# A three-stage graph network kernel of loops is rewritten as four unrolled stages, with another order of work in each

## The chip, the cores and the metric

The kernel runs on one core of a Trainium2 chip. The metric is the time of one execution in microseconds of the device. The core has five engines with instruction streams of their own: PE (TensorE: matmuls and transposes), DVE (VectorE), ACT (ScalarE), POOL (GpSimd) and SP (SyncE). They run side by side and wait for one another on semaphores. Here POOL issues all the transfers whose rows are picked by an index (gathers and scatters), and SP nearly all the plain ones.

## The reference, cut to what matters

`_layernorm` is a layer norm without weights. There are 100000 nodes of 64 features (x) and 50000 edges; `dst` is sorted, so the edges of one target node are neighbours.

```python
h = jnp.maximum(_layernorm(x), 0.0)
def _gcn_conv(x, src, dst, W, b, n):
    return jax.ops.segment_sum((x @ W)[src], dst, num_segments=n) + b
x = x + _gcn_conv(relu(_gcn_conv(h, src, dst, W1, b1, n)), src, dst, W2, b2, n)   # two hops
h = jnp.maximum(_layernorm(x), 0.0)
m = jnp.concatenate([h[dst], h[src], edge_attr @ W_e + b_e], -1) @ W_pre + b_pre  # messages
# per target node: degree, mean, min, max, std of m over its edges; three scalers by log degree
agg = jnp.concatenate([mean, mn, mx, std], -1)
out = jnp.concatenate([h, agg, agg * (log_deg / avg_log), agg * (avg_log / log_deg)], -1)
x = x + (out @ W_post + b_post) @ W_lin + b_lin
```

## The kernel before

The edges are cut into 98 groups of 512 (`GROUP`), four to a partition in 128 partitions, and each step works on one group. Everything with an index goes 128 rows at a time, so a group takes four indirect transfers of each kind: `gather` (L599) and `scatter` (L603) on POOL issue 1960 in all, 1568 gathers and 392 scatters. Since `dst` is sorted, a sum over a target's edges is a running scan along the 512 edges of a group (DVE, `tensor_tensor_scan`); the last edge of a segment carries the result, and only that edge's row is scattered to `out` (the others have an index out of bounds). A node that has edges gets a slot, the place of its last edge; the rows of a hop (`hop1`, `hop2`) lie in DRAM by slot.

There are three stages, each a loop over the groups written with `turns`: nine or thirteen steps in a row, then a hardware loop of four steps a round (`SLOTS` = 4 buffers), then the rest.

Stage 1 (`step1` on POOL and PE, `grow` on DVE). Gather x[src] (`x8`), layer norm, transpose, scan (`scan12`, L1181), product with W1 (`hop_product`), save to hop1. Beside it the dense part of all nodes (`dense_product`, `dense12` L1188) and the gather of x[dst] (`ends`, two of the four per group). DVE also writes two one-hots per tile of 128 edges (`one_hots`, L1205 and L1206), from which PE counts the edges of each node (`count`), and PE adds four matmuls for nothing (`keep_warm`). The indices come back from DRAM per group (`rec_d`).

Stage 2 (`step2`). A table of slots is on hand. Per group DVE writes one-hots of the source (`one_hots_src`, L1216), PE looks the slots up (`look_up`, 32 matmuls), DVE picks them out (`find`, L1231), POOL gathers hop1 rows by them and the other two tiles of x[dst]. Then scan and product with W2 as in stage 1. The slots go out to DRAM.

Stage 3 (`step3`). Gather hop2 by slot, add it to x (both ends, `x2`), layer norm (`moments`: sums L1159, centred L1161, sums of squares L1167), `cat` and `hd` (L1396, L1398), transposes on PE into catT and hdT (copied by ACT, L1018 and L1023), messages, ACT makes the inputs of two scans (L994, L995, L999), DVE scans sums and squares (L1347) and extremes (L1356), PE turns the sums back (`back`), ACT scales to means and squares them (`scaled`, L973, L977), DVE subtracts (`spread`, L1334, L1336), ACT takes the root (L981), PE transposes (`spread_transposes`), ACT copies (L987), PE multiplies (`finals`, 16 matmuls into the one PSUM buffer pF) and DVE combines (`final`, L1367 to L1373). The lags are SCAN = 1, SPREAD = 2, FINISH = 3 and SCATTER = 5 groups: in one step DVE runs the sums, centred, `spread` of the group two back, `scan_sums`, sums of squares, `scan_extremes`, `cat`, `hd`, and `final` of the group three back; PE runs `finals` (three back), `spread_transposes`, the transposes of this group, `back` and the messages; ACT runs `sums_in`, the square, `extremes_in`, the roots, `spread_out`, catT, `scaled` and hdT.

Every engine works through its list in the order written. `need` and `wait_ge` are waits, `mm` (L687) the helper that records matmuls.

Of the kernel before, what the change touches and what calls it, by code (L numbers as in the profile page):

```python
# [11 lines left out]
TILES = 4  # L35
GROUP = TILES * P
GROUPS = -(-E // GROUP)
SLOTS = 4
LAST = divmod(GROUPS - 1, SLOTS)
HALF = TILES // 2  # L40

RESULT = 2
SAVE, STORE = 2, 5


FOUND, GATHER, GROW = 1, 2, 3


SCAN, SPREAD, FINISH, SCATTER = 1, 2, 3, 5
EP = GROUPS * GROUP  # L50
TAIL = (E - (GROUPS - 1) * GROUP) // TILES
DTAIL = (N - (2 * GROUPS - 1) * GROUP) // TILES
DEFAULT = EP
FAR = 1 << 20
LOW = -3.0e38


CHUNKS = 4
WIDE = -(-N // (P * CHUNKS))
COLS = CHUNKS * WIDE  # L60
BANK = COLS // 2
WARM = 4
EPS = 1e-5
SYNC_WEIGHTS = 14
BINS = 32
assert GROUPS % SLOTS == 2 and 0 < DTAIL <= P and (E - (GROUPS - 1) * GROUP) % TILES == 0


def need(eng, sem, value):

    if not isinstance(value, int) or value > 0:
        eng.wait_ge(sem, value)  # L72
# [7 lines left out]
class Order:  # L80


    def __init__(self, eng, sem, n, start=0):
        self.eng, self.sem, self.n, self.start = eng, sem, n, start

    def begin(self, turn):
        self.base, self.k = turn * self.n + self.start, 0

    def link(self, ins):
        ins.then_inc(self.sem, 1)  # L90
        self.k += 1
        self.eng.wait_ge(self.sem, self.base + self.k)

    def end(self):
        assert self.k == self.n, (self.k, self.n)


def turns(eng, step, first=SLOTS + 1, last=1):

    for g in range(first):
        step(*divmod(g, SLOTS))
    start, at = divmod(first, SLOTS)
    rounds = (GROUPS - first - last) // SLOTS
    with eng.Fori(start, start + rounds) as i:
        for s in range(at, at + SLOTS):
            step(i + s // SLOTS if s >= SLOTS else i, s % SLOTS)
    for g in range(first + rounds * SLOTS, GROUPS):  # L110
        step(*divmod(g, SLOTS))


def before(i, s, n=1):

    back = -((s - n) // SLOTS)
    if isinstance(i, int) and i < back:
        return None
    return (i - back if back else i), (s - n) % SLOTS


def following(i, s):

    if isinstance(i, int) and (i, s) == LAST:
        return None
    return (i, s + 1) if s + 1 < SLOTS else (i + 1, 0)


def after_last(stage, lag):

    for g in range(GROUPS - lag, GROUPS):
        stage(*divmod(g, SLOTS))


def late(i, s):


    return isinstance(i, int) and SLOTS * i + s >= GROUPS - SLOTS


def uses(s):

    return len(range(s, GROUPS, SLOTS))


def gnn(nc, x, src, dst, edge_attr, W1, b1, W2, b2, deg_hist, W_e, b_e, W_pre, b_pre,
        W_post, b_post, W_lin, b_lin, out):
    with ExitStack() as ctx:
        def sb(name, shape, dt=F32):
            return ctx.enter_context(nc.sbuf_tensor(name, shape, dt))  # L150

# [3 lines left out]
        def each_slot(name):  # L155
            return [sem(f"{name}_{s}") for s in range(SLOTS)]
# [5 lines left out]
        xboth_d = nc.dram_tensor("xboth_d", (GROUPS * P, 2 * TILES * D), F32).ap()  # L162
        slots_d = nc.dram_tensor("slots_d", (EP, 1), I32).ap()
        masks_d = nc.dram_tensor("masks_d", (1, 2 * EP), BF16).ap()
        sidx_d = nc.dram_tensor("sidx_d", (EP, 1), I32).ap()

        rec_d = nc.dram_tensor("rec_d", (EP, 5), I32).ap()
        low512_d = nc.dram_tensor("low512_d", (1, EP), F16).ap()
        frec_d = nc.dram_tensor("frec_d", (EP, 3), F32).ap()


        R = GROUPS
        big = [sb(f"big{n}", [P, GROUP]) for n in range(12)]
        cnt, whole, deg, logd, rlogd, keep, same_next = (t[0:R, :] for t in big[0:7])
        dsti, nexti, previ, srci = (t[0:R, :].bitcast(I32) for t in big[8:12])
        masks_b = sb("masks_b", [R, 2, GROUP], BF16)
        ones = sb("ones", [P, COLS])
        sidx_all = sb("sidx_all", [R, GROUP], I32)
        part_i = sb("part_i", [R, GROUP], I32)
        rec_all = sb("rec_all", [R, GROUP, 5], I32)  # L180
        low512_all = sb("low512_all", [R, GROUP], F16)
        frec_all = sb("frec_all", [R, GROUP, 3])
        ends = sb("ends", [1, 2, P])
        first_idx = sb("first_idx", [P, 2, SLOTS, TILES], I32)
        carry = sb("carry", [1, R + 1])
        carry_col = sb("carry_col", [R, 1])
        upper = sb("upper", [P, P])
        iota_hi = sb("iota_hi", [P, COLS], F16)
        row_of = sb("row_of", [P, CHUNKS])
        hot_lo = [sb(f"hot_lo{k}", [P, P], F16) for k in range(TILES)]  # L190
        hot_hi = [sb(f"hot_hi{k}", [P, COLS], F16) for k in range(TILES)]
        hot = [sb(f"hot{s}", [P, CHUNKS, GROUP], F16) for s in range(2)]
        slot_f = sb("slot_f", [P, TILES])
        table_hi = sb("table_hi", [P, CHUNKS, WIDE], F16)
        table_lo = sb("table_lo", [P, CHUNKS, WIDE], F16)
# [4 lines left out]

# [41 lines left out]

        ps = ctx.enter_context(nc.psum_tensor("ps", [P, 8, 512], F32))

        s_init = sem("constants_set")
        s_ident0 = sem("identity_cleared")
        s_ident = sem("identity_set")
        s_first = sem("first_ends_loaded")
        s_ld = sem("edges_loaded")
        s_wld = sem("weights_loaded")  # L250
        s_iota = sem("positions_set")
        s_dv = sem("setup_vector")
        s_pe = sem("setup_products")
        s_ac = sem("setup_scalar")
        s_rec = sem("records_stored")
        s_tab = sem("slot_table")
        s_tabpe = sem("slot_sums")
        s_def = sem("defaults_stored")
        s_wrow = sem("weight_rows_moved")
        s_wready = sem("weights_ready")  # L260
        s_recready = sem("records_ready")
        s_fready = sem("degree_records_ready")


        L = []
        for layer in (1, 2):
            n = lambda t: f"{t}{layer}"
            b = {}
            b["rec"] = [sb(n(f"rec{s}_"), [P, TILES, 5], I32) for s in range(SLOTS)]
            b["xd"] = [sb(n(f"xd{s}_"), [P, HALF, D]) for s in range(SLOTS)]  # L270
            if layer == 2:
                b["slots"] = [sb(n(f"slots{s}_"), [P, TILES], I32) for s in range(SLOTS)]
                b["low512"] = [sb(n(f"low512{s}_"), [P, GROUP], F16) for s in range(SLOTS)]
# [13 lines left out]
            for t in ("idx_loaded", "inputs_loaded", "rows_gathered", "ends_gathered",  # L287
                      "rows_saved", "hop_stored", "dense_stored"):
                b[t] = each_slot(n(t + "_l"))
# [1145 lines left out]
```

## Time and profile before

| | us |
|---|---|
| time before, median of 3 runs | 2779.81 (2774.86 to 2781.89) |
| span of the profiled execution | 3568.2 |
| busy PE, DVE, ACT, POOL in that span | 2534.4, 2048.9, 1250.9, 2030.2 |
| POOL: gathers of hop rows / of x rows / scatters | 784 / 784 / 392 |
| matrix clock granted, stages 1, 2, 3 (of 1) | 0.74, 0.76, 0.83 |

The profiled execution is 788 us longer than the timed ones, so not every stall in it belongs to the kernel. A line of a timeline is the start, the length, the engine, the source line and the operation; in brackets is the idle time of that engine just before it and what ended it ("issue" where nothing that is seen held the engine, "remote" where an event from outside the view did). A line of grouped instructions gives count, busy time, the mean length in ns, and the idle time ahead of the group.

### The profile page before, as it was taken

The page shows a single profiled execution, that of the slowest core. Times are in us where ns is not written, and L with a number is a line of the kernel's source. Part 1 is how long each engine was busy: PE and PEld are TensorE (multiplying, and loading weights), DVE is VectorE, ACT ScalarE, POOL GpSimd, SP SyncE. Part 2 cuts the span into 40 slices and gives each one's busy share as a digit, 9 for nine tenths or more (in the row PEclk, how much of TensorE's full clock was granted, in tenths as well). Part 3 has the DMA queues.
Part 4 walks back from the last instruction along what each step waited for, and adds up shares of the span by engine and source line. Part 5 has one row for each costly group of instructions (what it writes and reads, how often), then busy time and mean ns, then how long its engine had stood idle before and what let it go on. Part 6 is the DMA issues. An engine that isn't in the chain of part 4 may idle for free.

```text
span 3568.2 us, 58667 instructions
## 1 busy us (share of the span) xinstructions
PE 2534.4 (71%) x13974; PEld 2159.8 (61%) x13974; DVE 2048.9 (57%) x5194; ACT 1250.9 (35%) x4516; POOL 2030.2 (57%) x1970
## 2 busy tenths in 40 slices
PE   3666666666666777777777778577777777777776
PEld 2444444454445777776777777556666666666665
DVE  5555555455556655555555555566666566666664
ACT  2333333333332222222222222454544454544443
POOL 4555555555654555555555555566666666666664
PEclk9767777768777777777777777688888888887888
DMA  2222222223323334343334343533333333333331
GB/s 76 78 73 75 78 77 78 75 80 80 83 75 77 71 78 77 77 77 77 77 77 76 75 77 87 105 73 79 80 77 76 78 80 75 79 75 79 79 79 32
DMA packets 402891, 274.25 MB, mean 77 GB/s; under 512 B 195179, under 2 KB 350976, under 8 KB 402749
## 3 DMA queue, kind: packets, MB, share of 16 engines
q1 hardware_dynamic: 338296, 211.75, 21.2%
q0 software_dynamic: 62720, 61.61, 12.6%
q10 hardware_dynamic: 1830, 0.38, 0.1%
q8 instruction: 17, 0.28, 0.0%
q14 instruction: 28, 0.22, 0.0%
HBM read 184.08 MB, written 92.13 MB: 77 GB/s over the span
## 4 chain that ended last, share of the span: by engine, by line
another core or an unknown queue 29%; DVE 21%; issue 20%; PE 16%; ACT 7%; SPq 4%; DVEq 1%; DMA 1%; ACTq 0%; POOL 0%; POOLq 0%
PE ps L687 12%; DVE ps L1231 3%; DVE S L1181 3%; DVE hot L1216 2%; DVE st L1159 2%; ACT sq L917 2%; DVE hot_hi L1206 2%; DVE big L1347 1%; ACT ms L973 1%; PE ps L857 1%; PE ps L870 1%; DVE st L1167 1%; DVE hot_lo L1205 1%; DVEq L72 1%
## 5 line engine op out<-in xcount | busy, mean ns | idle before, releaser
L599 POOL DMA_INDIRECT x<-hop,slots x784 | 790.1, 1008 | 685.9 <-DVE slots L1235 401.4
L917 ACT ACTIVATE sq<-xc 128x64 f32<-128x64 f32 x1176 | 284.2, 243 | 1248.4 <-DVE xc L1161 1069.5
L599 POOL DMA_INDIRECT x<-in_x_dram,rec x376 | 375.0, 997 | 435.9 <-DMA rec<-rec_d 305.8
L603 POOL DMA_INDIRECT out_dram<-z,sidx x392 | 450.2, 1149 | 281.0 <-DVE z L1373 155.5
L687 PE MATMUL ps<-table_hi,hot 128*128 128x196 f16 x1568 | 453.7, 337 | 196.5 <-DVE slots L1235 185.0
L687 PE MATMUL ps<-w,S 65*128 65x64 f32 x1568 | 393.1, 405 | 272.9 <-ACT z L941 218.9
L687 PEld LDWEIGHTS ps<-w,S 65*128 65x128 f32 x1568 | 383.9, 328 | 307.0 <-issue 283.7
L687 PE MATMUL ps<-table_lo,hot 128*128 128x196 f16 x1568 | 452.4, 337 | 3.5 <-issue 3.5
L599 POOL DMA_INDIRECT xd<-in_x_dram,rec x376 | 380.4, 1012 | 115.0 <-issue 114.7
L1231 DVE SCALAR_TENSOR_TENSOR ps<-iota_hi,rec,ps 128x196 f32<-128x196 f16 x392 | 141.5, 422 | 445.9 <-remote 431.9
L687 PEld LDWEIGHTS ps<-table_hi,hot 128*128 128x128 f16 x1568 | 220.0, 140 | 235.0 <-issue 177.8
L1188 DVE TENSOR_TENSOR o<-ps,x 128x256 f32<-128x256 f32 x196 | 79.8, 407 | 453.5 <-remote 386.0
L687 PE MATMUL ps<-w_dense,dT 65*128 65x64 f32 x1568 | 242.7, 294 | 49.2 <-issue 48.8
L687 PE MATMUL ps<-hot_hi,hot_lo 128*128 128x392 f16 x784 | 218.4, 407 | 74.5 <-DVE hot_hi L1206 49.5
L687 PEld LDWEIGHTS ps<-f_xn,big 128*128 128x128 f32 x784 | 225.4, 321 | 65.9 <-issue 56.9
L687 PEld LDWEIGHTS ps<-w_dense,dT 65*128 65x128 f32 x1568 | 231.6, 220 | 49.2 <-issue 45.7
L687 PE MATMUL ps<-f_xn,big 128*128 128x192 f32 x784 | 256.0, 411 | 4.5 <-DVE z L1373 2.6
L1181 DVE TENSOR_TENSOR_SCAN S<-kp,S,hT 64x512 f32<-64x512 bf16 x194 | 248.8, 1282 | 4.2 <-ACT hT L958 4.1
L687 PE MATMUL ps<-big,wcat 128*128 128x512 f32 x196 | 145.6, 834 | 147.8 <-ACT big L1018 83.3
L687 PE MATMUL ps<-f_h,S 65*128 65x192 f32 x784 | 233.8, 382 | 0.8 <-issue 0.7
L687 PEld LDWEIGHTS ps<-table_lo,hot 128*128 128x128 f16 x1568 | 218.1, 139 | 19.3 <-issue 4.5
L917 ACT ACTIVATION_READ_ACCUMULATOR sq<-xc 128x1 f32 x1176 | 219.2, 186 | 0.0
(201 smaller groups left out, 5013.7 us busy)
## 6 DMA issues: line engine op xcount, KB each, us to landing
hop<-z SPq DMA_DIRECT2D x196, 128.0 KB
x<-xboth_d SPq DMA_DIRECT2D x98, 256.0 KB
masks<-masks_d SPq DMA_DIRECT2D x98, 256.0 KB
x<-in_x_dram SPq DMA_DIRECT2D x195, 128.0 KB
out_dram<-o SPq DMA_DIRECT2D x195, 128.0 KB
kp<-masks_d SPq DMA_DIRECT2D x196, 64.0 KB
xboth_d<-x SPq DMA_DIRECT2D x98, 128.0 KB
xboth_d<-xd SPq DMA_DIRECT2D x196, 64.0 KB
```

Source lines behind the costliest of these rows:

```text
L72: eng.wait_ge(sem, value)
L599: pool.indirect_dma_start(dest, None, table, bass.IndirectOffsetOnAxis(ap=index.bitcast(U32), axis=0)).then_inc(done, 16)
L603: pool.indirect_dma_start(table, bass.IndirectOffsetOnAxis(ap=index.bitcast(U32), axis=0), source, None, bounds_check=N - 1, oob_is_err=Fa ...
L687: return M(o, l, r, start=start, stop=stop)
L857: ins = T(pR[:, k * P:(k + 1) * P], c["r1"][s % 2][:, k:GROUP:TILES], ident[:, :])
L917: ins = A(b["sq"][:, k, :], b["xc"][:, k, :], ACT.Square, accum_out=b["st"][:, 1, k:k + 1])
L1159: o.link(V.tensor_reduce(b["st"][:, 0, lo:hi], rows, AX, ALU.add))
L1181: V.tensor_tensor_scan(b["S"][s % 2][0:D, :], b["keep"][s][:, :], b["hT"][s % 2][:, :], state, ALU.mult, ALU.add).then_inc(b["scanned"], 1)
L1188: V.tensor_tensor(b["o"][s][:, :, :], b["pO"][:, 0:TILES * D].rearrange("p (k f) -> p k f", f=D), b["x8"][s][:, TILES:2 * TILES, :], ALU.a ...
L1206: V.tensor_scalar(hot_hi[k][:, :], iota_hi[:, :], b["rec"][s][:, k, 3:4].bitcast(F32), None, ALU.is_equal).then_inc(b["hot_ready"], 1)
L1216: ins = V.tensor_scalar(hot[s % 2][:, ch, :], q["low512"][s][:, :], row_of[:, ch:ch + 1], None, ALU.is_equal)
L1231: pick = V.scalar_tensor_tensor(pFound[:, k, 0:WIDE], iota_hi[:, 0:WIDE], q["rec"][s][:, k, 4:5].bitcast(F32), pFound[:, k, 0:WIDE], ALU.i ...
```

## The change

All loops are unrolled, and the work is put into four stages. Transfers by SP hold four groups at once (`BATCH` = 4). Indices, slots and degree factors stay in SBUF; the DRAM copies `rec_d`, `slots_d`, `frec_d` and `sidx_d` are gone. The number of indirect transfers is the same, 1960 (368 + 392 + 16 + 392 + 8 + 392 + 392), and so is that of the scans.

Stage 0 (new): POOL gathers 23 of the 25 batches of x[dst] (`ends`, 368 gathers). Beside it DVE writes the counting one-hots and PE counts; the slots of all nodes are worked out, and `augment` writes x again with the slot as a 65th column (`xaug_d`: 49 loads of 512 KB and 49 stores of 532 KB on ACT's queue). POOL waits for all those stores. Stage 1: 392 gathers (`sources`) of 65-column rows, so each brings its slot along; no look-up is left. Stage 2: 392 gathers of hop1 (`hops`). The remaining 16 and 8 gathers of x[dst] stand behind stages 1 and 2. Stage 3: gathers of hop2 (`own`) and scatters eight groups behind (`results`).

Gone are `look_up` with `one_hots_src` and `find`, `keep_warm`, and in `finals` the identity matmul that added x2 (a DVE add into t0 stands for it). The squares of stages 1 and 2, up to eight small ACT instructions with accumulators per group, become one ACT square and one DVE reduction. In stage 3 the lags change (sums, extremes and `back` two groups behind, means and spread three, finals five) and so does the order on PE, ACT and DVE:

```diff
-            def ends(b, i, s, at):
-
-                for k in range(HALF):
-                    index = first_idx[:, 1, s, at + k:at + k + 1] if isinstance(i, int) and i == 0 else (
-                        b["rec"][s][:, at + k, 1:2])
-                    gather(b["xd"][s][:, k, :], x, index, b["ends_gathered"][s])
...
+            def ends(n):
+                need(pool, xd_stored[n % 3], 16 * (n // 3))
+                if n == 0:
+                    pool.wait_ge(s_first, 16)
+                if n == 1:
+                    pool.wait_ge(s_keys, 1)
+                settle(pool)
+                for t in range(groups_in(n) * TILES):
+                    g, k = divmod(t, TILES)
+                    index = first_idx[:, g, k:k + 1] if n == 0 else dst_i[:, k, BATCH * n + g:BATCH * n + g + 1]
+                    gather(xdrow[n % 3][:, t, :], x, index, xd_gathered[n % 3])
+
+            def sources(g):
+                b, q = divmod(g, BATCH)
+                if b >= XS_N:
+                    pool.wait_ge(xs_stored[b % XS_N], 16 * (b // XS_N))
+                    pool.wait_ge(rows_read, BATCH * (b - XS_N) + q + 1)
+                settle(pool)
+                for k in range(TILES):
+                    gather(XS[b % XS_N][:, q * TILES + k, :], xaug_d, src_i[:, k, g:g + 1], xs_gathered[b % XS_N][q])
...
+            for n in range(EARLY):
+                ends(n)
+            pool.wait_ge(s_cols, 1)
+            for n in range(NXA):
+                pool.wait_ge(xa_stored[n], 16 * len(range(n, NB, NXA)))
+            for g in range(G):
+                sources(g)
+            ends(EARLY)
+            for n in range(2):
+                pool.wait_ge(hop_stored[n], 16 * len(range(n, EB, 2)))
...
+            def results(g):
+                pool.wait_ge(out_ready, g + 1)
                 settle(pool)
                 for k in range(TILES):
-                    gather(q["x8"][s][:, k, :], hop1, q["slots"][s][:, k:k + 1], q["rows_gathered"][s])
-
...
-            def look_up(i, s):
-
-                g = SLOTS * i + s
...
-            def keep_warm():
-
-                for _ in range(WARM):
-                    mm(ps[:, 7, :], iota_hi[:, 0:P], iota_hi[:, 0:GROUP])
...
-            def finals(i, s):
...
-                need(pe, c["out_ready"], g)
-                for k in range(TILES):
-                    mm(pF[:, k, 0:3 * D], c["r2"][s][:, k:GROUP:TILES], f_xn[:, :], stop=False)
-                    mm(pF[:, k, 0:D], ident[:, :], c["x2"][s][:, TILES + k, :], start=False, stop=False)
-                    mm(pF[:, k, 0:3 * D], c["hdT"][s][:, k * P:(k + 1) * P], f_h[:, :], start=False, stop=False)
-                    ins = mm(pF[:, k, 0:3 * D], c["msT"][:, k * P:(k + 1) * P], f_ms[:, :], start=False)
-                ins.then_inc(c["final_done"], 1)
...
+            def finals(j):
+                pe.wait_ge(msT_ready, j + 1)
+                need(pe, final_order, 2 * j)
+                for k in range(TILES):
+                    mm(pF[:, k, 0:3 * D], r2[j % R2_N][:, k:GROUP:TILES], f_xn[:, :], stop=False)
+                    mm(pF[:, k, 0:3 * D], hdT[j % R2_N][:, k * P:(k + 1) * P], f_h[:, :], start=False, stop=False)
+                    ins = mm(pF[:, k, 0:3 * D], msT[j % 2][:, k * P:(k + 1) * P], f_ms[:, :], start=False)
+                ins.then_inc(final_done, 1)
...
+            def inputs(j):
...
+            for i in range(G + 5):
+                if i >= 5:
+                    finals(i - 5)
+                if 1 <= i <= G:
+                    inputs(i - 1)
+                if 2 <= i < G + 2:
+                    back(i - 2)
+                if 1 <= i <= G:
+                    messages(i - 1)
+                if 3 <= i < G + 3:
+                    spread(i - 3)
...
+            def inputs(j):
...
+            def means_out(j):
...
+                need(act, var_ready, j - 1)
+                A(m2[j % 2][:, :, :], ms[j % 2][:, :, 0:D], ACT.Square).then_inc(moments_read, 1)
...
+            for i in range(G + 5):
+                if 2 <= i < G + 2:
+                    sums(i - 2)
+                if 4 <= i < G + 4:
+                    spread_out(i - 4)
+                if 1 <= i <= G:
+                    inputs(i - 1)
+                if i < G:
+                    square3(i)
+                if 2 <= i < G + 2:
+                    extremes(i - 2)
+                if 3 <= i < G + 3:
+                    means_out(i - 3)
+                if i < G:
+                    root3(i)
+                if 3 <= i < G + 3:
+                    spread_root(i - 3)
...
+                V.tensor_scalar(hot_lo[k][:, :], iota_hi[:, 0:P], lo_t[:, k, g:g + 1], None, ALU.is_equal)
+                V.tensor_scalar(hot_hi[k][:, :], iota_hi[:, :], hi_t[:, k, g:g + 1], None, ALU.is_equal).then_inc(s_hot, 1)
...
+            def augment(b):
...
+                    V.tensor_copy(xa[b % NXA][0:rows, :, 0:D], xl[n % NXL][0:rows, :, :]).then_inc(s_copied, 1)
+                V.tensor_copy(xa[b % NXA][0:rows, :, D:W],
+                              slot_t[0:rows, b * BT:(b + 1) * BT].rearrange("p (k o) -> p k o", o=1)).then_inc(s_slot, 1)
...
+            def spread_in(j):
+                dve.wait_ge(moments_read, j + 1)
+                V.tensor_tensor(m2[j % 2][:, :, :], ms[j % 2][:, :, D:2 * D], m2[j % 2][:, :, :],
+                                ALU.subtract).then_inc(var_in, 1)
...
+            def final(j):
+                dve.wait_ge(final_done, j + 1)
...
+                V.tensor_tensor(t1[:, :, :], pF[:, :, 2 * D:3 * D],
+                                frec[:, 2, :, j:j + 1].to_broadcast([P, TILES, D]), ALU.mult).then_inc(final_order, 1)
+                V.tensor_tensor(t0[:, :, :], pF[:, :, 0:D], x2[j % X2_N][:, TILES:, :], ALU.add)
+                dve.wait_ge(final_order, 2 * j + 1)
+                for k in range(TILES):
+                    ins = V.scalar_tensor_tensor(t2[:, k, :], pF[:, k, D:2 * D], frec[:, 1, k, j:j + 1],
+                                                 t1[:, k, :], ALU.mult, ALU.add)
+                ins.then_inc(final_order, 1)
+                dve.wait_ge(final_order, 2 * j + 2)
+                need(dve, out_stored3[j % O_N], 64 * (j // O_N))
+                V.tensor_tensor(o_rows[j % O_N], t0[:, :, :], t2[:, :, :], ALU.add).then_inc(out_ready, 1)
...
+            for i in range(G + 6):
+                if i < G:
+                    both_ends(i)
+                if 1 <= i <= G:
+                    inverse3(i - 1)
+                if i < G:
+                    row_sums3(i)
+                if 1 <= i <= G:
+                    normal3(i - 1)
+                if i < G:
+                    centred3(i)
+                if 2 <= i < G + 2:
+                    scan_sums(i - 2)
+                if 3 <= i < G + 3:
+                    spread_in(i - 3)
+                if i < G:
+                    sums_of_squares3(i)
+                if 3 <= i < G + 3:
+                    spread(i - 3)
+                if 2 <= i < G + 2:
+                    scan_extremes(i - 2)
+                if i >= 5 and i < G + 5:
+                    final(i - 5)
```

## Rows read from the trace of the kernel before

**Rows 1.** Grouped instructions of POOL: the hop gathers and the scatters.

```profile
L599 POOL DMA_INDIRECT x<-hop,slots x784 | 790.1, 1008 | 685.9 <-DVE slots L1235 401.4 <-issue 207.0 <-DMA slots<-slots_d 63.3
L603 POOL DMA_INDIRECT out_dram<-z,sidx x392 | 450.2, 1149 | 281.0 <-DVE z L1373 155.5 <-issue 124.2 <-DMA slots<-slots_d 1.2
```

**Rows 2.** POOL's timeline in stage 3, the first gathers of two steps in succession.

```profile
2308.37 0.99 POOL L599 DMA_INDIRECT x<-hop,slots  x1 [0.30 <-issue]
...
2318.81 0.99 POOL L599 DMA_INDIRECT x<-hop,slots  x1 [0.30 <-issue]
```

**Rows 3.** ACT and POOL timelines in stage 1, at a stall.

```profile
610.55 0.59 ACT L958 ACTIVATE hT<-ps 64x512 f32<-64x512 f32 x1 [9.36 <-remote]
...
606.17 0.94 POOL L599 DMA_INDIRECT xd<-in_x_dram,rec  x1 [0.30 <-issue]
```

**Rows 4.** POOL's timeline: the three long waits at the start of a stage.

```profile
62.16 0.95 POOL L599 DMA_INDIRECT x<-in_x_dram,rec  x1 [25.50 <-DMA rec<-rec_d]
...
1146.72 1.09 POOL L599 DMA_INDIRECT x<-hop,slots  x1 [30.92 <-DVE slots L1235]
...
2240.87 0.94 POOL L599 DMA_INDIRECT x<-hop,slots  x1 [12.70 <-DMA hop<-z]
```

**Rows 5.** Page: the counting matmuls, and the queue of plain transfers (packets, MB, share).

```profile
q1 hardware_dynamic: 338296, 211.75, 21.2%
...
L687 PE MATMUL ps<-hot_hi,hot_lo 128*128 128x392 f16 x784 | 218.4, 407 | 74.5 <-DVE hot_hi L1206 49.5
```

**Rows 6.** DVE and POOL timelines: a one-hot beside a gather, then a scan beside one.

```profile
600.07 0.41 DVE L1206 TENSOR_SCALAR hot_hi<-iota_hi,rec 128x784 f16<-128x784 f16 x1
...
599.92 0.95 POOL L599 DMA_INDIRECT xd<-in_x_dram,rec  x1 [0.30 <-issue]
...
2718.34 1.28 DVE L1347 TENSOR_TENSOR_SCAN big<-masks,big 128x512 f32<-128x512 bf16 x1 [1.00 <-ACT big L995]
...
2718.75 1.65 POOL L599 DMA_INDIRECT x<-hop,slots  x1 [0.30 <-issue]
```

**Rows 7.** Grouped instructions of DVE in stage 3, shapes kept apart.

```profile
L1356 DVE TENSOR_TENSOR_SCAN big<-masks,big 128x512 f32<-128x512 bf16 x98 | 124.7, 1273 | 0.0
...
L1167 DVE TENSOR_REDUCE st<-sq 128x8 f32<-128x512 f32 x98 | 64.6, 659 | 0.7 <-issue 0.7
...
L1334 DVE TENSOR_TENSOR z<-ms,z 128x256 f32<-128x256 f32 x98 | 41.4, 422 | 133.6 <-ACT z L977 105.9 <-issue 27.3
...
L1336 DVE TENSOR_SCALAR o<-z 128x256 f32<-128x256 f32 x98 | 31.0, 316 | 3.4
```

**Rows 8.** DVE's timeline in stage 3: the four multiply-adds of one `final`.

```profile
2722.75 0.86 DVE L1370 SCALAR_TENSOR_TENSOR z<-ps,frec,z 128x64 f32<-128x64 f32 x4
```

**Rows 9.** ACT's timeline in stage 3: five operations of one step.

```profile
2714.97 1.14 ACT L973 ACTIVATE ms<-ps,frec 128x128 f32<-128x128 f32 x4 [4.01 <-remote]
2716.14 0.42 ACT L977 ACTIVATE z<-ms 128x256 f32<-128x256 f32 x1
2716.47 0.57 ACT L1023 ACTIVATE S<-ps 64x512 f32<-64x512 f32 x1
...
2718.33 0.63 ACT L927 ACTIVATE sq<-xc 128x512 f32<-128x512 f32 x1
2718.99 0.78 ACT L999 ACTIVATE big<-ps,sbias,sign 128x512 f32<-128x512 f32 x1
```

**Rows 10.** PE's timeline in stage 3: transposes, then finals, then transposes again.

```profile
2700.05 0.66 PE L870 MATMUL ps<-ident,cat 128*128 128x128 f32 x4 [0.79 <-issue]
...
2712.87 0.85 PE L687 MATMUL ps<-f_xn,big 128*128 128x192 f32 x2
...
2714.99 0.63 PE L687 MATMUL ps<-f_xn,big 128*128 128x192 f32 x2
...
2716.32 0.63 PE L687 MATMUL ps<-f_xn,big 128*128 128x192 f32 x2
...
2722.62 1.09 PE L870 MATMUL ps<-ident,cat 128*128 128x128 f32 x4 [1.84 <-DVE hd L1398]
```

More of the change, by code:

```diff
@@ L77, in settle, with __init__, __call__ @@
     eng.nop(nofuse=True)
[L80 to L89, printed above, removed]
+class Link:
+    def __init__(self, eng, sem):
+        self.eng, self.sem, self.k = eng, sem, 0
+    def __call__(self, ins):
         ins.then_inc(self.sem, 1)
         self.k += 1
[L92 to L143, printed above, removed]
+        self.eng.wait_ge(self.sem, self.k)
+class Room:
+    def __init__(self, nc, at, end):
+        self.nc, self.at, self.end = nc, at, end
+    def __call__(self, name, shape, dt=F32):
+        size = BYTES[dt]
+        for n in shape[1:]:
+            size *= n
+        t = self.nc.alloc_sbuf_tensor_at(name, shape, dt, offset=self.at)
+        self.at += -(-size // 32) * 32
+        assert self.at <= self.end, (name, self.at, self.end)
+        return t
 def gnn(nc, x, src, dst, edge_attr, W1, b1, W2, b2, deg_hist, W_e, b_e, W_pre, b_pre,
@@ new lines, in gnn @@
+        iota_hi = a4("iota_hi", [P, COLS], F16)
+        counts = a4("counts", [P, COLS])
+        filled = a4("filled", [P, COLS])
+        within = a4("within", [P, COLS])
+        not_first = a4("not_first", [P, COLS])
+        slot_t = a4("slot_t", [P, COLS])
+        upper = a4("upper", [P, P])
+        ones = a4("ones", [P, GROUP])
+        rsum, rank_b, base0, base1, base2 = (a4(f"rank{n}", [P, NB]) for n in range(5))
+        ends = a4("ends", [1, 2, P])
+        carry = a4("carry", [1, R + 1])
@@ L661, in out3, with own @@
+            for n in range(2):
+                pool.wait_ge(hop_stored[n], 16 * EB)
+            def own(g):
+                if g >= Y_N:
+                    pool.wait_ge(summed, g - Y_N + 1)
                 settle(pool)
                 for k in range(TILES):
[L663 to L667 removed]
+                    gather(Y[g % Y_N][:, k, :], hop2, slots_i[:, g, k:k + 1], hop2_gathered[g % Y_N])
@@ new lines, in _, with square3 @@
+            for I in range(STEPS + 4):
+                if I < STEPS:
+                    square(I)
+                if I >= 4 and I != G + 3:
+                    hop_rows(I - 4)
+                if I == G + 2:
+                    hop_rows(G - 1)
+                if 2 <= I < STEPS + 2:
+                    evacuate(I - 2)
+                if I < STEPS:
+                    root(I)
+            def square3(i):
+                act.wait_ge(rows_read3, i + 1)
+                need(act, sumsq_ready3, i - 1)
+                A(sq3[i % 2][:, :, :], xc3[i % 2][:, :, :], ACT.Square).then_inc(squared3, 1)
```

1692 lines of the change are left out of this document (769 added, 923 removed).

## The prediction

> **What bounds the kernel now.** I read the page first, then the grouped instructions of POOL, then single timelines where POOL stood still, and last stage 3 engine by engine. The busy shares mislead: PE is the busiest engine, and POOL is busy for only 2030 of 3568 us, yet POOL sets the time of the timed runs. In the grouped view a gather takes 1.008 us and a scatter 1.149 us [rows 1]; in the timeline 0.30 us lies between any two of them, in which POOL waits for nothing that is seen [rows 2]. So POOL needs 1568 x 1.308 + 392 x 1.449 = 2051 + 568 = 2619 us to issue its 1960 transfers. The median is 2780, so 161 us are left for every start, hand-over and drain; the three long waits between stages alone are 25.5, 30.9 and 12.7 us [rows 4]. Hence POOL is close to back to back wherever the timed kernel is in a stage. Where the profile is longer than the timed runs, ACT stands for 9.36 us with an end "remote" while POOL goes on issuing [rows 3]: those stalls I take to be the profiler's. So I use lengths of instructions from the profile, and not its stalls; sums go against the 2780, not against the span of 3568.
>
> In stage 3 one step of POOL is 4 x 1.308 + 4 x 1.449 = 11.0 us; two steps in succession were 10.44 us apart [rows 2]. Every loop between the other engines that closes in less than that is hidden.
>
> **What the change removes from POOL: nothing.** There are 1960 transfers before and after, and rows of 65 columns in place of 64 are the same issue. The look-up, `find`, `keep_warm` and the DRAM copies lie beside POOL. What can be gained is a part of the 161 us: the wait for `rec` [rows 4], the 30.9 us in which the first slots are looked up, and waits on `slots_d` (63.3 + 1.2 us of the profile's idle [rows 1]). What can be lost is the cover: a loop that gets longer than POOL's step.
>
> **Stage 0.** 16 gathers with the first indices, then a wait for the transposed keys: at about 35 us, bounded by the 27 us at which POOL has finished these 16 and the 62 us of the old path through DRAM [rows 4]. Then 352 x 1.308 = 460, so POOL ends at 495 us. Beside it, counting: 218 us of PE in 392 tiles [rows 5], so 0.56 us per tile, and it ends near 255. Then the copy of x with slots: 25.1 MB in and 26.1 MB out. The plain queue moved 211.75 MB in 21.2% of 3568 us [rows 5], about 280 GB/s, so 51.2 MB take 183 us; with the table that ends near 450, hidden behind the gathers. At half that rate it would end near 630 and cost 135; I take it at nothing and keep that for the range.
>
> Do the one-hots slow the gathers that they run beside? A gather that ran beside a one-hot took 0.95 us, as one alone, while a gather beside a scan took 1.65 [rows 6]. So I put nothing for the one-hots and leave the scans' toll as it is (392 scans before and after, inside the means of rows 1). The Trainium skill ("SBUF — State Buffer", section "Who interferes with whom") says otherwise: copy, cast and tensor_scalar can take the port pair that VectorE shares with GpSimd, which then blocks, descriptor writing included. The row here doesn't agree; what the rule would make of the time is the third rival below.
>
> **Stages 1 and 2.** POOL per step: 4 x 1.308 = 5.2 us. DVE per step: six 128x256 operations at 0.42 [rows 7], the normalisation of 512 columns taken as 0.66 and the sums of squares at 0.66 [rows 7], a scan at 1.28 [rows 6], 0.3 for the small ones: 5.4. These two are level, so I take 5.7 for stage 1 and 5.6 for stage 2 (bounds 5.2 and 6.3, 98 steps each: minus 90 to plus 125 us in all). Stage 1 then ends at 495 + 559 = 1054. The hand-over holds three steps of lag and a store of four groups, in part behind the 16 gathers kept for it: 18 us against the 12.7 of the old one [rows 4]. Stage 2 ends at 1054 + 18 + 549 = 1621, and stage 3 begins at 1636 after 15 more.
>
> Before, two stages held the same 1176 gathers plus 392 more: up to here the new kernel is about level with the old one. Stage 3 decides.
>
> **Stage 3, the new loop.** I followed what each wait of the new order needs until it came back to its start. `final` of group i-6 is the last thing in DVE's step. pF is one buffer, so PE's `finals`(i-5), first in PE's step, wait for that `final`. PE's transposes (`inputs`(i-1)) stand behind those finals. ACT's step has catT and hdT of (i-1) ahead of the square of i, `extremes`(i-2) and `means_out`(i-3). DVE's `spread_in`(i-3), in the middle of its step, waits for that `means_out`, and behind it are sums of squares, `spread`, `scan_extremes` and `final`(i-5). That is one loop, run once per step:
> - finals: 12 matmuls. A k took 1.33 us with the identity matmul (2714.99 to 2716.32 in [rows 10]); by columns 576 of 640 stay, so 1.20, and 4.8 for four. The first k of a batch took 2.12 [rows 10], so 1.91 without the identity. I take one slow k and three fast: 5.5. Bounds 4.8 and 7.6.
> - eight transposes: 2 x 0.66 = 1.3 fast, 2 x 1.09 = 2.2 slow [rows 10]. I take 1.3. catT's copy lies beside the second half.
> - ACT: hdT 0.57, square 0.63, extremes 0.78, four means 1.14, their square 0.42 [rows 9]: 3.5.
> - DVE: subtraction 0.42, sums of squares 0.66, clamp 0.32, scan 1.27 [rows 7], t1 and t0 0.42 each (the shape of the subtraction), four multiply-adds 0.86 [rows 8]: 4.4.
> - hand-overs: no row prices one; I take 0.4 for all, bounds -0.7 (the operations of rows 9 overlap by up to 0.1 us each) and 0.4.
>
> 5.5 + 1.3 + 3.5 + 4.4 + 0.4 = 15.1 us per step. Bounds 13.3 and 18.1. In the old order `spread`(i-2) used moments of ACT's step before, and ACT's hdT had no successor in the same step, so no such loop went through all three engines; POOL's 11.0 covered what there was. New against old: 15.1 - 11.0 = 4.1 us, 98 times.
>
> POOL's gathers run ahead by up to 12 groups and then wait for `summed`; behind that wait on POOL stand the scatters, eight groups back, which have lain ready. So POOL idles, and what is late next is the loop itself.
>
> 98 x 15.1 = 1480, 45 for the fill (three steps), 10 for the last scatters: 1636 + 1480 + 55 = 3171, say 3170. With 13.3 and 18.1 it is 2994 and 3465; with stages 0 to 2 as bounded somewhat more on either side.
>
> **The rivals.**
> - POOL stays last in stage 3. The loop would have to close in less than POOL's 11.0 us; break-even with the old 2780 is (2780 - 1691) / 98 = 11.1 us. For it: instructions may be shorter where nothing is recorded, and I have the loop from code and not from a trace. Against it: 4 us in 15 would have to be missing. Then the sum is POOL's: 2619 + 6 (head) + 8 (keys) + 10 (stores) + 18 + 15 + 45 + 10 = 2731, range 2690 to 2800, faster by some 2%.
> - The loop binds and the matrix clock stays low in it, since PE then has pauses in each step: transposes took 1.09 us after a pause and 0.66 in a busy stretch [rows 10]. All of finals and transposes slow: 18.1 us, 3465. This is the upper end of my own forecast, and slower than before.
> - One-hots hold POOL up in stage 0. Worked out as a mechanism: 392 tiles, each with one wide one-hot at 0.41 us [rows 6] and a narrow one of at most as much, so 160 to 320 us more POOL time in stage 0, and 3330 to 3490 in the sum. The gather at 0.95 us [rows 6] speaks against it. By the rule of the skill quoted above this is what would be seen.
>
> **How the numbers follow.** The loop binds, fast or mixed clock: 0.66. The loop binds at the low clock: 0.07. One-hots block: 0.03. POOL stays last: 0.24, of which 0.04 come out within 0.3% of the old time and 0.20 faster. A difference under about 0.3% can't be told from none here. Faster 0.20, same 0.04, slower 0.76. The predicted time is the likeliest case's, 3170, with its own range 2960 to 3400. The range that is to hold the time 8 times in 10 must reach to POOL's case: 2720 to 3420.
>
> **What would show it.** Right, if in stage 3 of the new trace a step is 13 to 18 us, POOL waits for `summed` or for results in every step, and the chain goes finals, transposes, hdT, means, `spread_in`, `final`. Wrong, if POOL is back to back in stage 3, with steps near 11 us. Stage 0 is right if POOL goes without a wait from about 35 to 495 us with gathers at 1.0 us; stages 1 and 2 if their steps are 5.2 to 6.3. The weakest number is the 15.1: it has about 4 us to spare, and stands on a loop that no row of the old trace shows as a whole.

## The result and the profile after

The changed kernel takes 3013.21 us (median of four, 3006.38 to 3015.28), the kernel before beside it 2777.34: a ratio of 1.0835, interval 1.0815 to 1.0854. It is slower by 236 us, where 390 were forecast (3170). Its profiled execution took 3012.3 us, as long as the others, so this profile is not stretched as the one before was.

The time goes nearly as the sum laid it out, stage by stage. On the page, POOL's grouped instructions (busy us, mean ns of one, idle time ahead of them and what ended it):

```profile
L518 POOL DMA_INDIRECT out_dram<-xdrow,sidx_i x392 | 418.3, 1067 | 450.1 <-DVE xdrow L1264 356.8
L514 POOL DMA_INDIRECT XS<-xaug_d,src_i x392 | 427.4, 1090 | 119.5 <-issue 118.6
L514 POOL DMA_INDIRECT Y<-hop,slots_i x392 | 379.6, 968 | 163.9 <-issue 119.8
L514 POOL DMA_INDIRECT XS<-hop,slots_i x392 | 394.0, 1005 | 123.9 <-issue 117.9
L514 POOL DMA_INDIRECT xdrow<-in_x_dram,dst_i x376 | 376.4, 1001 | 126.3 <-issue 114.3
```

Inside stages 0, 1 and 2 there is nothing but the 0.30 us between two transfers ("issue"); POOL waits only at the starts of stages (12, 5 and 44 us). In stage 3 the scatters wait for 357 us in all for DVE's last addition of a result. A gather costs 0.97 to 1.09 us (1.01 in [rows 1]) and a scatter 1.07 (1.15).

| | forecast, us | trace of after, us |
|---|---|---|
| first gather with transposed keys | 35 | 35.8 |
| end of stage 0 | 495 | 494.4 |
| end of stage 1 (last source gather) | 1054 | 1041.3 |
| first hop gather | 1072 | 1067.7 |
| end of stage 2 (last hop gather) | 1621 | 1580.9 |
| start of stage 3 | 1636 | 1635.3 |
| from the start of stage 3 to the end | 1535 | 1377.0 |
| of this, POOL's first gather to its last scatter | | 1367.9 |
| one step of stage 3 | 15.1 | 13.65 |

One step of stage 3, in the timelines of DVE, PE, ACT and POOL (in this order; over most of the stage it repeats every 13.65 us to the hundredth):

```profile
2205.86 0.85 DVE L1259 SCALAR_TENSOR_TENSOR t<-ps,frec,t 128x64 f32<-128x64 f32 x4
...
2216.53 0.43 DVE L1241 TENSOR_TENSOR m<-ms,m 128x256 f32<-128x256 f32 x1 [5.51 <-ACT m L883]
...
2219.51 0.85 DVE L1259 SCALAR_TENSOR_TENSOR t<-ps,frec,t 128x64 f32<-128x64 f32 x4
...
2206.85 1.00 PE L599 MATMUL ps<-f_xn,r 128*128 128x192 f32 x2 [0.20 <-DVE t L1259]
...
2211.66 0.49 PE L599 MATMUL ps<-f_ms,msT 128*128 128x192 f32 x2
2211.99 0.60 PE L726 MATMUL ps<-ident,cat 128*128 128x128 f32 x4
...
2212.62 0.60 ACT L869 ACTIVATE catT<-ps 128x512 f32<-128x512 f32 x1 [4.79 <-PE ps L726]
2213.12 0.58 ACT L873 ACTIVATE hdT<-ps 64x512 f32<-64x512 f32 x1
2213.72 0.63 ACT L848 ACTIVATE sq<-xc 128x512 f32<-128x512 f32 x1
2214.26 0.76 ACT L863 ACTIVATE u<-ps,sbias,sign 128x512 f32<-128x512 f32 x1
2214.92 1.13 ACT L879 ACTIVATE ms<-ps,frec 128x128 f32<-128x128 f32 x4
2216.08 0.42 ACT L883 ACTIVATE m<-ms 128x256 f32<-128x256 f32 x1
...
2208.04 1.00 POOL L518 DMA_INDIRECT out_dram<-xdrow,sidx_i  x1 [3.38 <-DVE xdrow L1264]
```

This is the loop of the prediction, link by link, each operation starting within 0.2 us of the end of the one before it. `final`'s multiply-adds end (2206.71), PE's finals start (2206.85), transposes follow (2211.99), ACT copies catT and hdT, squares, makes the inputs of the extremes and the means, DVE's `spread_in` has waited 5.51 us for those means (2216.53), and the next multiply-adds end at 2220.36. POOL stands idle for 3.38 us in each step.

### The profile page after: what moved, and what is told of

Its sections match the earlier page's. It is cut to its first block, busy times and chain, and to the rows that moved or that the text cites. A ratio compares the mean times of both kernels' runs of the same rounds, so it can differ in the third digit from the quotient of the medians.

```text
span 3012.3 us, 34434 instructions
## 1 busy us (share of the span) xinstructions
PE 2202.5 (73%) x9690; PEld 1807.4 (60%) x9690; DVE 1849.1 (61%) x4699; ACT 1039.1 (34%) x2360; POOL 2012.9 (67%) x1969
## 4 chain that ended last, share of the span: by engine, by line
PE 34%; POOL 24%; issue 16%; DVE 11%; ACT 8%; DMA 6%; SPq 2%; DVEq 0%; POOLq 0%; ACTq 0%
PE ps L599 27%; POOL XS L514 12%; POOL xdrow L514 12%; DVE r L1235 4%; ACT ms L879 3%; DVE t L1259 3%; ACT u L863 2%; PE ps L680 2%; PE ps L682 2%; DMA kp<-masks_d 2%; DMA out_dram<-XD 2%; PE ps L726 2%; ACT m L883 1%; DVE t L1254 1%; DVE var L1247 1%
## 5 line engine op out<-in xcount | busy, mean ns | idle before, releaser
L518 POOL DMA_INDIRECT out_dram<-xdrow,sidx_i x392 | 418.3, 1067 | 450.1 <-DVE xdrow L1264 356.8
L514 POOL DMA_INDIRECT XS<-xaug_d,src_i x392 | 427.4, 1090 | 119.5 <-issue 118.6
L514 POOL DMA_INDIRECT Y<-hop,slots_i x392 | 379.6, 968 | 163.9 <-issue 119.8
L514 POOL DMA_INDIRECT XS<-hop,slots_i x392 | 394.0, 1005 | 123.9 <-issue 117.9
L514 POOL DMA_INDIRECT xdrow<-in_x_dram,dst_i x376 | 376.4, 1001 | 126.3 <-issue 114.3
L599 PE MATMUL ps<-w_dense,dT 65*128 65x64 f32 x1568 | 375.6, 421 | 3.4 <-ACT dT L830 3.4
L599 PE MATMUL ps<-f_xn,r 128*128 128x192 f32 x784 | 281.8, 446 | 22.4 <-DVE t L1259 22.4
L599 PEld LDWEIGHTS ps<-f_xn,r 128*128 128x128 f32 x784 | 212.7, 319 | 57.8 <-issue 55.2
L680 PE MATMUL ps<-ident,h 128*64 128x128 f32 x392 | 104.0, 421 | 179.2 <-issue 179.2
L599 PE MATMUL ps<-f_h,hdT 65*128 65x192 f32 x784 | 223.3, 371 | 0.0
L682 PE MATMUL ps<-ident,h 128*64 128x128 f32 x784 | 208.0, 421 | 0.0
```

The source lines that it names most:

```text
L514: pool.indirect_dma_start(dest, None, table, bass.IndirectOffsetOnAxis(ap=index.bitcast(U32), axis=0)).then_inc(done, 16)
L518: pool.indirect_dma_start(table, bass.IndirectOffsetOnAxis(ap=index.bitcast(U32), axis=0), source, None, bounds_check=N - 1, oob_is_err=Fa ...
L599: return M(o, l, r, start=start, stop=stop)
L680: T(pT[J % 2][0:D, k:GROUP:TILES], rows[:, k, :], ident[:, :])
L682: ins = T(pD[J % 2][0:D, k * P:(k + 1) * P], h8[J % 2][:, TILES + k, :], ident[:, :])
```

## The experiments

Which theory: **the loop** (DVE, PE, ACT, once per step) sets stage 3, and POOL has some 3 us to spare. Rivals: POOL, or PE's length and clock as such, set the step. Besides: why POOL waited 44 us between stages 2 and 3 where 15 were forecast, and whether stage 3 of the kernel before was really bound by POOL.

**One scatter in place of four, changed kernel** (a1_one_scatter).

```diff
-                for k in range(TILES):
+                for k in range(1):
                     scatter(out, sidx_i[:, k, g:g + 1], o_rows[g % O_N][:, k, :], out_stored3[g % O_N])
```

The waits that count the scattered rows go down with it (16 in place of 64).

> The changed kernel with one scatter per group in stage 3 in place of four (three quarters of the results are not written). Loop theory: POOL has 3 us to spare in each step of 13.65 us, so the steps keep their length and only the last scatters fall away: 3005 to 3015 us. POOL theory: 4 us less per step, 2620 us.

3010.99 us (one run); stage 3 is 1368.8 us long on POOL, against 1367.9. Taking 294 of 392 scatters away, some 400 us of POOL's time, changes nothing: POOL doesn't set stage 3 of the changed kernel. Single steps did change: 13.13, 13.13 and 14.70 us take turns in this trace, which is 13.65 on average. The traces with the loads apart and without the shared row (below) show such turns too with all scatters in place, so they don't come from the scatters.

**The same in the kernel before** (b1_one_scatter).

> The kernel before with one scatter per group in stage 3 in place of four (three quarters of the results are not written). If POOL bounded stage 3 of the kernel before (11.0 us per step), its step falls to 6.7 us and the next loop of the other engines, put at 9.3 to 9.8 us, is last: 120 to 170 us less, 2607 to 2657 us. If stage 3 was bound by another engine or a loop already, the time stays near 2777 us.

2583.32 us, 197 less (0.9289 of the kernel before, interval 0.927 to 0.9308). So there POOL did set stage 3, and the scatters' time shows in full until the next loop is last. This trace isn't stretched either, and up to stage 3 it is the kernel before. POOL's timeline at the two hand-overs, then DVE's `final` in stage 3, the second one four steps after the first:

```profile
847.31 1.10 POOL L599 DMA_INDIRECT x<-hop,slots  x1 [14.69 <-DVE slots L1235]
...
1637.58 0.94 POOL L599 DMA_INDIRECT x<-hop,slots  x1 [12.15 <-DMA hop<-z]
...
2205.13 0.42 DVE L1367 TENSOR_TENSOR z<-ps,frec 128x256 f32<-128x256 f32 x1
...
2241.83 0.42 DVE L1367 TENSOR_TENSOR z<-ps,frec 128x256 f32<-128x256 f32 x1
```

Stage 3 starts at 1637.6 us, and in the changed kernel at 1635.3: the new stages 0 to 2 and the old stages 1 and 2 are equally long in these two traces, as forecast ("about level"). The step without the scatters is 36.70 / 4 = 9.18 us, just under the 9.3 to 9.8 expected. The fall of 197 us is above the 120 to 170 expected, because POOL's step was longer than the 11.0 of the prediction, which took the mean gather of stages 2 and 3 together. In stage 3 alone (trace of before, from 2240 us on) a gather took 1.046 us:

```profile
L599 POOL DMA_INDIRECT x<-hop,slots x392 | 410.2, 1046 | 191.9 <-issue 114.6 <-DMA slots<-slots_d 63.3 <-DMA hop<-z 12.7
```

4 x (1.046 + 0.30) + 4 x (1.149 + 0.30) = 11.18 us, and 98 x (11.18 - 9.18) = 196.

**The means ahead of the copies, changed kernel** (e1_means_first).

```diff
                     spread_out(i - 4)
+                if 3 <= i < G + 3:
+                    means_out(i - 3)
                 if 1 <= i <= G:
                     inputs(i - 1)
...
                     extremes(i - 2)
-                if 3 <= i < G + 3:
-                    means_out(i - 3)
```

> The changed kernel with one move in ACT's order of stage 3: the means (means_out of i-3) come ahead of the copies of catT and hdT (inputs of i-1). Nothing else differs. Loop theory: spread_in no longer waits behind PE's finals. What is left is the same loop through the square: finals 5.1, transposes 1.1, hdT 0.6, square 0.6, then on DVE sums of squares, spread, scan, final to its multiply-adds 3.8, hand-overs 0.3: 11.5 us instead of 13.65. 98 x 2.15 = 211 us less: about 2800 us. Rival (PE's finals at the lower clock, or POOL, set the step as such): the order on ACT doesn't matter, 3013 us within 10.

2850.73 us (1.0289 of the kernel before, interval 1.0258 to 1.0319). A move of five ACT instructions per step, with no work taken away, is worth 162 us, though 50 less than expected. On POOL stage 3 is 1233.1 us long, 135 less; the rest is a shorter wait ahead of it (13.6 in place of 44 us, below). Timelines of DVE, then of PE:

```profile
2204.02 0.84 DVE L1259 SCALAR_TENSOR_TENSOR t<-ps,frec,t 128x64 f32<-128x64 f32 x4
...
2213.26 0.69 DVE L1204 TENSOR_REDUCE st<-sq 128x8 f32<-128x512 f32 x1 [3.77 <-ACT sq L848]
...
2216.06 0.84 DVE L1259 SCALAR_TENSOR_TENSOR t<-ps,frec,t 128x64 f32<-128x64 f32 x4
...
2205.01 0.76 PE L599 MATMUL ps<-f_xn,r 128*128 128x192 f32 x2 [1.58 <-DVE t L1259]
...
2206.72 0.77 PE L599 MATMUL ps<-f_h,hdT 65*128 65x192 f32 x2
2207.28 0.84 PE L599 MATMUL ps<-f_ms,msT 128*128 128x192 f32 x2
...
2211.01 0.60 PE L726 MATMUL ps<-ident,cat 128*128 128x128 f32 x4
```

As the theory has it, DVE's stall moved on from `spread_in` to the sums of squares, behind the square that still stands after the copies. Most steps are 12.04 us, not 11.5: the finals took 6.0 us (2205.01 to 2211.01) instead of 5.14, because in the middle of them pairs of passes went from 0.49 to 0.84 us, the lower clock. In about one step in five nearly all of the finals were that slow, and the step was 13.29; on average it is 12.30. So the clock is a part of the price, and the rival has that much right. But the step got shorter although the finals got longer: the order decides. The granted clock alone doesn't: from 1700 to 2600 us it was 0.83 here, and 0.84 in the trace of the changed order with its loads apart (e3_loads_apart, below), whose stage 3 was 1370.3 us long. The rows are e1, then e3 (busy us of PE, PEld, DVE, ACT, POOL, then granted clock, DMA share, GB/s):

```profile
1700.00:2600.00 900.00, 683.09 (x3069) 605.83 (x3070) 601.73 (x1397) 468.25 (x1029) 669.18 (x585) 0.83 0.33 84
```

```profile
1700.00:2600.00 900.00, 622.75 (x2772) 508.51 (x2772) 541.23 (x1254) 425.78 (x923) 581.62 (x528) 0.84 0.29 76
```

**The copies behind everything that DVE waits for** (e2_inputs_late).

```diff
-                if 1 <= i <= G:
-                    inputs(i - 1)
                 if i < G:
                     square3(i)
...
                     means_out(i - 3)
+                if 1 <= i <= G:
+                    inputs(i - 1)
```

> The changed kernel with ACT's copies of catT and hdT (inputs of i-1) moved behind the square, the extremes and the means of stage 3. Nothing else differs. Loop theory: no operation of DVE in the same step waits behind PE's finals any more, the loop final - finals - final is 5.1 + 1.7 = 6.8 us, and POOL is last again with 4 gathers and 4 scatters in 10.5 to 10.8 us: 98 x 2.9 = 285 us less, about 2730 us, below the 2777 of the kernel before. Rival (finals at the lower clock, or catT and messages a step later, set a new loop): 2850 us or more.

2700.34 us: 313 less than the changed kernel, and faster than the kernel before (0.974, interval 0.9713 to 0.9767). Of the 313 us, 288 are stage 3, as expected (285), and 29 the shorter wait ahead of it. Stage 3 is 1079.7 us, 11.02 per step, where POOL's 4 gathers and 4 scatters were put at 11.0. POOL's grouped instructions:

```profile
L514 POOL DMA_INDIRECT Y<-hop,slots_i x392 | 420.5, 1073 | 134.7 <-issue 119.9 <-DMA hop<-zb 14.9
L518 POOL DMA_INDIRECT out_dram<-xdrow,sidx_i x392 | 408.7, 1043 | 130.7 <-issue 117.9 <-DVE xdrow L1264 12.8
```

The scatters' wait for DVE fell from 357 to 13 us, and POOL is back to back. This is the case of the first rival in the prediction (POOL last, 2731), brought about: what the changed kernel lost hung on one place in one engine's list.

**The wait between stages 2 and 3.** In the trace of after the wait starts long before it is seen. The timelines of SP, DVE and POOL:

```profile
1243.93 2.52 SPq L389 DMA_DIRECT2D kp<-masks_d  x1
...
1289.29 1.28 DVE L1143 TENSOR_TENSOR_SCAN S<-kp,S,hT 64x512 f32<-64x512 bf16 x1 [31.17 <-issue]
...
1635.34 0.94 POOL L514 DMA_INDIRECT Y<-hop,slots_i  x1 [44.09 <-DMA hop<-zb]
```

In the middle of stage 2 SP loads what stage 3 needs first, sixteen loads within some 50 us. A mask load (kp) issued behind them took 45.3 us from its issue to landing; that is 1289.2 us, just ahead of the scan, so it is what kept DVE for 31 us. Over the time from 1300 to 1550 us the median of such loads was 9.3. The row of this load among the transfers issued from 1243 to 1246 us (size, us to landing):

```profile
kp<-masks_d SPq DMA_DIRECT2D x1, 256.0 KB, 45.3
```

POOL went on gathering, ahead of the others, so the delay was paid at the end of the stage, when POOL had to wait for hop rows still to be made. Two edits, one for each suspect: the burst of loads is put apart (e3_loads_apart, e3_again), or a node without edges gets the slot of the last edge at or before it, so that the gathers of hop rows no longer go to one default row (e4_no_shared_row).

```diff
                 if I == G + 24:
                     sp.wait_ge(s_done0, 1)
                     settle(sp)
-                    for b in range(2):
-                        load_masks3(b)
-                        load_edges3(b)
-                if I == G + 28:
+                if I in (G + 24, G + 32):
+                    load_masks3((I - G - 24) // 8)
+                if I in (G + 28, G + 36):
+                    load_edges3((I - G - 28) // 8)
+                if I == G + 44:
...
-                    for b in range(XB_N):
-                        load_batch3(b)
+                if I in (G + 44, G + 52, G + 60):
+                    load_batch3((I - G - 44) // 8)
```

> The changed kernel, with the loads of stage 3's first inputs, which SP issues in two bursts in stage 2 (2 mask loads, 8 edge loads, 6 row loads within 8 steps), put 4 to 8 steps apart over 36 steps. Question: the 44 us for which POOL waits between stages 2 and 3, where 15 were forecast; in the trace the mask load kp landed 35 us after its issue in the middle of the burst, and DVE stood 31 us ahead of a scan. Burst theory: the stall and with it 30 us go, about 2983 us. Rival (the transfer engines are full from the gathers of hop rows, burst or not): the stall comes later or in pieces, 3000 to 3015 us.

```diff
-            link(V.tensor_scalar(slot_t[:, :], within[:, :], float(DEFAULT), None, ALU.add))
+            link(V.tensor_scalar(slot_t[:, :], counts[:, :], float(DEFAULT), 0.0, ALU.add, ALU.max))
```

> The changed kernel with the slot of a node without edges changed: instead of the one default row, it gets the slot of the last edge at or before it, so that the gathers of hop rows are spread (61 in 100 sources have the default row; the results of the hops differ from the reference's by this). Shared-row theory for the transfer engines' load in stage 2 (share 0.8 to 0.98, software queue 61 to 69% against 14% in stage 1 for as many rows): the share falls under 0.5, the stall ahead of the scan goes, POOL waits about 15 instead of 44 us between stages 2 and 3: 2980 to 2990 us. Rival (it is the burst of loads): share and stall stay, 3013 us. In both cases stage 3 keeps its step of 13.65 us.

2979.17 us with the loads apart and 2968.66 without the shared row (11 less than expected, for POOL waits 4.7 us and not 15). But the variants e1 and e2, on the same chip as these two, waited only 14 to 15 us there with the loads in a burst, so there the two edits take only some 5 and 10 us off the wait. To see what an edit is worth where the wait is long, the changed kernel itself had to stand beside it on one chip:

> The changed kernel itself once more, beside the next runs on one chip. In its own trace POOL waited 44 us between stages 2 and 3 (with a stall of 31 us ahead of a scan); in two variants that touch only stage 3, run on another chip, the wait was 14 to 15 us. If the wait belongs to the kernel, it is 40 to 45 us again and the time 3010 to 3015; if it belongs to the chip or the run, it is about 15 us here and the time about 2985.

> The changed kernel with the loads of stage 3's first inputs 4 to 8 steps apart, on the same chip as the changed kernel. Burst theory: the wait between stages 2 and 3 is 10 us and the time 2970 to 2985 whatever the changed kernel shows here; if the changed kernel waits 44 us here, the difference is 30 us, and if it waits 15 us, 5 us. Rival (the full transfer engines alone): no difference between the two.

On this chip the changed kernel took 2996.97 us and waited 36 us; with the loads apart it took 2975.68 and waited 11. POOL's timeline in these two, then the row of the software queue, which carries POOL's gathers (packets, MB, share of the transfer engines' time), in stage 2 (1300 to 1550 us) of after, of e2 and without the shared row:

```profile
1625.62 0.94 POOL L514 DMA_INDIRECT Y<-hop,slots_i  x1 [36.29 <-DMA hop<-zb]
```

```profile
1599.30 0.95 POOL L515 DMA_INDIRECT Y<-hop,slots_i  x1 [11.13 <-DMA hop<-zb]
```

```profile
q0 software_dynamic: 6203, 6.37, 62.9%
```

```profile
q0 software_dynamic: 6245, 6.40, 41.5%
```

```profile
q0 software_dynamic: 6208, 6.37, 12.5%
```

The burst theory holds for 21 us, in a comparison on one chip. The shared row is what fills the transfer engines. With it the gathers' share was 41.5 to 67.2% in eight traces (41.5 to 57.5% on the chip of e4), and without it 12.5% for the same number of packets. No stall is left there, and POOL waits 4.7 us. Either edit takes the stall away, so it needed both; for the shared row this is seen only on a chip where the stall was 5 to 7 us (e1 and e2). How long the stall is (5 to 31 us in variants with the same stage 2) differs from run to run or chip to chip; why was not settled.

**Both edits** (f1_late_apart: the order of e2, the loads of e3).

> The changed kernel with both edits: ACT's copies of catT and hdT behind the means in stage 3, and the loads of stage 3's first inputs apart in stage 2. POOL should be last from end to end: head 36, stage 0 460, stages 1 and 2 547 + 21 + 515 + 10, hand-overs 15, stage 3 1075 to 1080, end 10: 2690 to 2697 us, 0 to 10 us under the edit of the order alone (2700), 3% under the kernel before.

2695.18 us: 0.9699 of the kernel before, interval 0.9674 to 0.9724, the lowest time of all. The edit of the loads adds little to that of the order, as expected: 5 us, between two chips, can't be told from nothing.

**More work for PE in stages 1 and 2** (w1_extra_matmuls).

```diff
                 need(pe, dense_ready, J - 1)
+                for _ in range(8):
+                    mm(pO[J % 2][:, 256:512], ident[:, :].bitcast(F16)[:, 0:P], ident[:, :].bitcast(F16))
```

> The changed kernel with eight more matmuls (fp16, 256 columns, results unused) ahead of each dense product in stages 1 and 2, where the granted clock was 0.50 although PE was busy for 88 to 94% of the time. If the added work lets the clock rise, PE's step falls from 5.15 to 4 us or less, POOL stays last, and the time is that of the changed kernel within 10 us or up to 30 us less. If the clock stays at 0.50, PE's step grows by about 1.7 us to 6.9, which is more than POOL's 5.2 to 5.6, and the time grows by 98 x 1.3 + 98 x 1.7 = 290 us.

3236.51 us, 240 more than the changed kernel on the same chip (2996.97), where 290 were expected; the clock stayed at 0.50, and a step of PE became 6.75 us long. PE's timeline in two steps of stage 1, of after and then with the extra matmuls:

```profile
801.84 1.06 PE L682 MATMUL ps<-ident,h 128*64 128x128 f32 x4
...
806.99 1.06 PE L682 MATMUL ps<-ident,h 128*64 128x128 f32 x4
```

```profile
1000.24 1.06 PE L682 MATMUL ps<-ident,h 128*64 128x128 f32 x4
...
1006.99 1.06 PE L682 MATMUL ps<-ident,h 128*64 128x128 f32 x4
```

So PE is level with POOL in the new stages 1 and 2: 5.15 us against 5.2 to 5.6.

## Why the prediction came out as it did

**POOL bounds the kernel before: right.** Shown by b1: three scatters less per step shorten the time by 197 us, and its stages are where the sum by transfers has them. Only the 11.0 us per step of stage 3 was a little short (11.18).

**Nothing is taken from POOL, and stages 0 to 2 are level: right, and the start of stage 3 to the microsecond by luck, since two errors cancel.** Stage 2 was put at 5.6 us per step, as DVE's 5.4 was taken to be level with POOL; it ran at POOL's 5.24 (513.2 us for 98), 36 us less. DVE was busy for only 3.3 us per step there; the engine that is level with POOL is PE, at the low clock (5.15), which the sum of these stages leaves out. The hand-over to stage 3 was put at 15 us; it was 54 from the last hop gather (10 of them eight more gathers, 44 the wait; in after_again the wait was 36). The term that failed is the hand-over: I priced SP's early loads for stage 3 at nothing and didn't name kp, which is queued behind them and which DVE waits for. Two smaller slips change nothing: the two old stages held the same 1176 gathers and not 392 more, and the copy of x is 25.7 MB and not 25.1.

**Stage 0: right.** Keys at 35.8 us, counting over at 245 us (255 forecast), the copy with slots hidden. The 164 gathers that ran beside counting (36 to 245 us) took 0.97 us on average, and the 189 behind it 1.02, where one alone took 0.94. That is 5 us beside the counting, so the one-hots did not hold POOL up. By the Trainium skill ("SBUF — State Buffer", section "Who interferes with whom") tensor_scalar can take the port pair that VectorE shares with GpSimd and block it; this trace shows no block of a size that matters.

**The loop in stage 3: right in its links, too long in its terms.** Each of its links stands in the trace, and e1 and e2 cut it on ACT, where the prediction put it. Its terms, forecast and measured: finals 5.5 and 5.14; transposes until hdT's copy starts 1.3 and 1.13; ACT 3.5 and 3.38; DVE 4.4 and 3.83; hand-overs 0.4 and 0.17. The sum is 15.1 and 13.65. The most mis-sized term is the overlap. The lengths of DVE's and ACT's operations were right (4.33 and 3.52 in the trace), but operations on one engine start before the end of the one ahead, by about 0.1 us each (catT's copy ends at 2213.22 and hdT's starts at 2213.12; the extremes end at 2215.02 and the means start at 2214.92). With the hand-overs this makes -0.47, and I added 0.4 where the bound of -0.7 was the nearer one: 0.87 of the 1.45 us. The finals are another 0.36. 98 x 1.45 = 142 of the 157 us by which the forecast was too long; the fill and the end of stage 3 are most of the rest (55 forecast, 39 measured).

**The rivals.** POOL didn't stay last (3.38 us of wait per step). The low clock throughout didn't come: in the trace of after the granted clock was 0.74 in stage 3, and the four k of the finals went 1.8, 1.1, 1.1, 1.1 us, one slow and three fast, as taken. The one-hots didn't block.

## What to carry to other kernels

When an order is rewritten, follow each wait of one step until it comes back to itself, through every engine: a buffer with one copy (pF) and an operation that stands behind an unrelated wait on its engine are enough to close a loop, and the loop's length, not any engine's busy share, is the step. (The runs cut the loop at the operation; a second copy of pF was not tried.) Then look for the operation whose inputs are ready and which only stands in the wrong place: here one move on ACT turned 8% slower into 3% faster. Loads that are moved early are not free either, if another load that is needed now stands behind them.

## What the runs showed of the hardware

- PE's clock. Its matmuls in stages 1 and 2 of the changed kernel ran at 0.50, the lower level (1.2 GHz), for 1100 us. The rows are the stretches of stages 1, 2 and 3 of after, then stages 1 and 2 with the extra matmuls; after the times come the busy us (and instructions) of PE, PEld, DVE, ACT, POOL, then granted clock, DMA share and GB/s:

```profile
495.00:1041.00 546.00, 496.03 (x2251) 458.00 (x2252) 437.44 (x1058) 207.36 (x474) 426.84 (x392) 0.50 0.46 129
1068.00:1581.00 513.00, 458.15 (x2117) 431.82 (x2117) 292.76 (x704) 172.26 (x441) 393.78 (x392) 0.50 0.83 116
1640.00:2980.00 1340.00, 950.19 (x4051) 776.82 (x4052) 793.12 (x1847) 626.50 (x1370) 780.34 (x766) 0.74 0.29 71
```

```profile
495.00:1041.00 546.00, 526.27 (x2494) 472.38 (x2495) 375.10 (x884) 172.35 (x395) 372.37 (x354) 0.50 0.39 111
1180.00:1769.00 589.00, 579.76 (x2745) 520.13 (x2746) 294.44 (x687) 167.49 (x429) 398.51 (x392) 0.50 0.52 100
```

  PE had been nearly idle before (11.5 us of work from 250 to 495 us), and then was busy for 89 to 98% of the time without the clock rising, while stage 3, with 71% and longer pauses, was granted 0.74. In the kernel before (trace of b1), with `keep_warm` and the look-up in place, stages 1 and 2 had 0.84 and 0.85 with PE busy for 90 and 91%. The extra matmuls didn't bring the clock up; what does was not settled.
- One row read by many. By an estimate from the 50000 random edges over 100000 nodes, 61 in 100 sources have no edge of their own and read the same row of the hop table. The gathers' share of the transfer engines in stage 2 was 41.5 to 67.2% with that row and 12.5% without it, while POOL's time to issue one stayed at 1.0 us.
